# One more key tile of the attention weights turned by DMA instead of TensorE, with the order of the work around it changed

## The edit

Eight key tiles go by DMA instead of seven, so the half buffers are 1024 columns wide instead of 896, and five tiles are transposed by TensorE. The short last tile moves from position 5 to position 3, the first tile by DMA from position 3 to position 4, and one score from position 9 to position 10. ScalarE writes the high half of the fourth query tile at position 11, behind two copies, instead of at position 8. On GpSimd, the short filling of the last tile now stands ahead of the low half of that query tile, and on VectorE the copies' differences stand ahead of the halves. In the output stage the broadcasts of the inverse sums have two slots instead of three, and two of the early scalings come at other positions.

```diff
-    ND = 7
+    ND = 8
     NP = NT - ND
     DW = ND * P
-    P_AT = (0, 1, 2, 5, 8, 11)
-    P_TILES = (7, 8, 9, 12, 10, 11)
+    P_AT = (0, 1, 2, 3, 8)
+    P_TILES = (8, 9, 10, 12, 11)
...
-    AT = {0: 1, 3: 2, 6: 3, 9: 0}
-    TURN_AT = {2: 3, 5: 4, 8: 5, 10: 0, 11: 1, 12: 2}
+    AT = {0: 1, 3: 2, 6: 3, 10: 0}
+    TURN_AT = {0: 3, 5: 4, 10: 0, 11: 1, 12: 2}
+    EXP_AT = {2: 1, 5: 2, 8: 3}
+    HI_AT = {2: 1, 11: 3}
+    FREES_BANK = (NP - TB, NP - TB, NP, TB, TB)
...
             if pos == 9 and after:
+                repeat_tail(pool, i, u + 1, 3)
                 halves_lo_pool(pool, i, u + 1, 3)
-                repeat_tail(pool, i, u + 1, 3)
...
-            if pos in (2, 5, 8) and after:
-                exp(act, i, u + 1, TURN_AT[pos] - 2)
+            if pos in EXP_AT and after:
+                exp(act, i, u + 1, EXP_AT[pos])
...
-            if pos in (2, 8) and after:
-                halves_hi_act(act, i, u + 1, TURN_AT[pos] - 2)
+            if pos in HI_AT and after:
+                halves_hi_act(act, i, u + 1, HI_AT[pos])
...
+            if pos in TURN_AT and exists(i, turn(u, pos)[0]):
+                split_p(i, *turn(u, pos))
             if pos in (0, 6) and after:
                 halves_lo_dve(dve, i, u + 1, 0 if pos == 0 else 2)
-            if pos in TURN_AT and exists(i, turn(u, pos)[0]):
-                split_p(i, *turn(u, pos))
...
-            pe.wait_ge(pT_lo_done, done(step - TB))
+            pe.wait_ge(pT_lo_done, done(step - FREES_BANK[n]))
...
-    EARLY_SCALED = {(-2, 4): 0, (-1, 1): 1, (-1, 5): 2}
+    EARLY_SCALED = {(-2, 4): 0, (-2, 8): 1, (-1, 1): 2}
     AHEAD_O = LEAD + 2
-    IR = 3
+    IR = 2
...
-        if (u, pos) == (3, 0):
+        if (u, pos) == (3, 1):
```

More of the change, by code:

```diff
@@ L1965, in attention @@
     TRIPS = UNITS // BODY
-    ND = 7
+    ND = 8
     NP = NT - ND
     DW = ND * P
-    P_AT = (0, 1, 2, 5, 8, 11)
-    P_TILES = (7, 8, 9, 12, 10, 11)
+    P_AT = (0, 1, 2, 3, 8)
+    P_TILES = (8, 9, 10, 12, 11)
     TAIL_AT = P_TILES.index(NT - 1)
     D_AT = [pos for pos in range(NT) if pos not in P_AT]
-    AT = {0: 1, 3: 2, 6: 3, 9: 0}
-    TURN_AT = {2: 3, 5: 4, 8: 5, 10: 0, 11: 1, 12: 2}
-    assert NP * BODY % RING == 0 and NP * BODY % TB == 0 and KP == NT * P and len(P_AT) == NP
+    AT = {0: 1, 3: 2, 6: 3, 10: 0}
[3 more added lines that the diff above has]
+    FREES_BANK = (NP - TB, NP - TB, NP, TB, TB)
+    assert NP * BODY % RING == 0 and NP == 5 and TB == 3 and KP == NT * P and len(P_AT) == NP
     ends = [0, KP, KP + NT * HD, KP + NT * HD + 2 * QW]
@@ L1997, in attention @@
     pT_dma = [chip.at(f"pT_dma{s}", [P, 2 * ND, QW], place, F16) for s, place in enumerate((46976, 16768))]
-    o_sb = chip.at("o_sb", [P, 2, QW], 20352)
+    o_sb = chip.at("o_sb", [P, 2, QW], 20864)
     t_min = chip.small("t_min", [P, 2 * QT])
@@ L2004, in attention, with t_bank @@
     low_rows = chip.small("low_rows", [P, 2])
-    def t_bank(m):
-        return psum[:, SB + m % TB, :]
+    def t_bank(n):
+        return psum[:, SB + n % TB, :]
     mask_in, k_in, q_in, v_in = (sem(name) for name in ("consts_in", "k_in", "q_in", "v_in"))
@@ L2439, in split_p @@
             act.wait_ge(pv_done, done(pv_before(i, u, n)))
-            act.copy(pT_hi[:, m % RING], t_bank(m)).then_inc(pT_hi_act, 1)
+            act.copy(pT_hi[:, m % RING], t_bank(n)).then_inc(pT_hi_act, 1)
             if n == TAIL_AT:
@@ L2520, in split_p @@
             r = slice(0, 96 if n == TAIL_AT else P)
-            dve.tensor_tensor(pT_lo[r, m % RING], t_bank(m)[r], pT_hi[r, m % RING], ALU.subtract).then_inc(pT_lo_done, 1)
+            dve.tensor_tensor(pT_lo[r, m % RING], t_bank(n)[r], pT_hi[r, m % RING], ALU.subtract).then_inc(pT_lo_done, 1)
         def invert(i, u):
@@ L2578, in transpose_p @@
         def transpose_p(i, u, n):
-            m, step, kt = NP * u + n, turn_step(i, u, n), P_TILES[n]
+            step, kt = turn_step(i, u, n), P_TILES[n]
             if n == 0:
@@ L2583, in transpose_p @@
                 pe.wait_ge(tail_done, done(tile(i, u, QT - 1)))
-            pe.wait_ge(pT_lo_done, done(step - TB))
+            pe.wait_ge(pT_lo_done, done(step - FREES_BANK[n]))
             for j in range(QT):
-                last = pe.transpose(t_bank(m)[:, P * j:P * (j + 1)], p_sb[u % 2][:, j, P * kt:P * (kt + 1)], ident)
+                last = pe.transpose(t_bank(n)[:, P * j:P * (j + 1)], p_sb[u % 2][:, j, P * kt:P * (kt + 1)], ident)
             last.then_inc(pT_done, 1)
@@ L2671, in output_and_experts @@
     EARLY_LOADS = (2, 6, 10)
-    EARLY_SCALED = {(-2, 4): 0, (-1, 1): 1, (-1, 5): 2}
+    EARLY_SCALED = {(-2, 4): 0, (-2, 8): 1, (-1, 1): 2}
     AHEAD_O = LEAD + 2
-    IR = 3
+    IR = 2
     w_raw = raw[:, 0:WR * 2 * D].rearrange("p (r h n) -> p r h n", r=WR, h=2)
-    inv_b = chip.at("inv_b", [P, IR, W], 50560)
+    inv_b = chip.at("inv_b", [P, IR, W], 51072)
     o_raw = raw[:, WR * 2 * D:WR * 2 * D + OR * W].rearrange("p (r n) -> p r n", r=OR)
```

## What the kernel has to compute

```python
# B, S, D = 4, 256, 512; keys: 1601 per batch; H, KVH, HD = 32, 8, 128
scores = einsum('bhqd,bhkd->bhqk', q, k) / sqrt(HD) + mask
probs  = softmax(scores, axis=-1)
out    = einsum('bhqk,bhkd->bhqd', probs, v)
x      = layernorm(x + out.transpose(0, 2, 1, 3).reshape(B * S, H * HD) @ Wo.T)
```

## Where the time went without the edit

| | |
|---|---|
| time, median of 3 | 2413.64 us (2413.25 to 2417.11) |
| the profiled execution's own time, its span | 2416.38 us, 2414.6 us |
| TensorE busy | 2368.8 us (98%) |
| VectorE, ScalarE, GpSimd busy | 1896.5 us (79%), 1601.2 us (66%), 1556.4 us (64%) |
| share of the chain that ended last | TensorE 73%, GpSimd 8%, DMA 4% |
| waits of TensorE, 1000 to 2300 us: for `pT_lo`, for `o_sb`, for the DMA transposes | 5.3 us, 5.0 us, 2.3 us |
| idle time of ScalarE before it writes `halves`, for a DMA transpose, same stretch | 33.3 us (even units) and 59.3 us (odd units) |
| idle time of GpSimd before `scale_o`, for the attended values, same stretch | 30.9 us |

### Its profile

The page is one execution under the profiler, slowest core; times in us unless marked ns, Lnnn a source line. Parts: engine busy times, 40 slices in busy tenths (PEclk is TensorE's granted clock), DMA queues, the critical chain, the costliest instruction groups (busy, mean ns, idle before and its releaser), DMA issues.

```text
span 2414.6 us, 46127 instructions
## 1 busy us (share of the span) xinstructions
PE 2368.8 (98%) x12414; PEld 1661.2 (69%) x12414; DVE 1896.5 (79%) x3219; ACT 1601.2 (66%) x3248; POOL 1556.4 (64%) x1429
## 2 busy tenths in 40 slices
PE   9999999999999999999999999999999999998998
PEld 8878888888888887555555555555555555556787
DVE  5899999996865436778888888888878888885764
ACT  3187777777652556777777878787787777874221
POOL 0077877877640235877877777777777877756552
PEclk9999999999999999999999999999999999999999
DMA  6334434434364446878777777878787777769663
GB/s 232 118 104 122 129 97 121 130 99 119 119 201 136 144 148 203 188 168 185 172 188 170 189 178 187 189 171 189 171 196 182 175 189 173 189 138 298 200 193 99
DMA packets 773631, 398.45 MB, mean 165 GB/s; under 512 B 493264, under 2 KB 728912, under 8 KB 773552
## 3 DMA queue, kind: packets, MB, share of 16 engines
q1 hardware_dynamic: 773552, 397.52, 63.2%
HBM read 183.85 MB, written 96.11 MB: 116 GB/s over the span
## 4 chain that ended last, share of the span: by engine, by line
PE 73%; POOL 8%; issue 7%; DMA 4%; ACT 3%; SPq 2%; DVE 2%; POOLq 0%; ACTq 0%; DVEq 0%
PE banks L206 20%; PE banks L208 20%; PE banks L207 20%; PE banks L2586 6%; PE banks L1137 4%; POOL v_sb L830 2%; SPq L2196 1%; POOL rstd L810 1%; ACT k_sb L914 1%; PE banks L436 1%; ACT square L904 1%; DMA pT_dma<-halves 1%; POOL s_lo L827 1%; POOL c_lo L802 1%; POOL u L830 1%
## 5 line engine op out<-in xcount | busy, mean ns | idle before, releaser
L1058 DVE TENSOR_SCALAR_CACHE_REDUCE flags<-abs_s,thr 128x1376 bf16<-128x1376 f32 x256 | 403.7, 1643 | 1.1
L2521 DVE TENSOR_TENSOR pT_lo<-banks,pT_hi 128x512 f16<-128x512 f32 (+1 forms) x384 | 258.4, 685 | 170.6 <-ACT pT_hi L2440 169.3
L206 PE MATMUL banks<-k_hi,q_hi 128*128 128x416 f16 (+1 forms) x1024 | 340.5, 333 | 1.1 <-DVE t_half L2481 1.1
L208 PE MATMUL banks<-k_hi,q_lo 128*128 128x416 f16 (+1 forms) x1024 | 340.5, 332 | 0.0
L207 PE MATMUL banks<-k_lo,q_hi 128*128 128x416 f16 (+1 forms) x1024 | 340.5, 332 | 0.0
L2440 ACT CAST pT_hi<-banks 128x512 f16<-128x512 f32 x384 | 218.1, 584 | 155.0 <-PE banks L2586 153.4
L2481 DVE CUSTOM_DVE_ANT_0 p_odd<-banks,minus_mask,guard_scalars 128x832 f32<-128x832 f32 x256 | 266.1, 1076 | 0.3 <-issue 0.3
L2481 DVE CUSTOM_DVE_ANT_0 p_even<-banks,minus_mask,guard_scalars 128x832 f32<-128x832 f32 x256 | 266.0, 1076 | 0.0
L2411 ACT ACTIVATE p_even<-p_even,t_min 128x1601 f32<-128x1601 f32 x128 | 209.4, 1636 | 4.4 <-DVE t_min L2485 1.4
L2411 ACT ACTIVATE p_odd<-p_odd,t_min 128x1601 f32<-128x1601 f32 x128 | 209.1, 1634 | 1.3 <-DVE t_min L2485 0.4
L914 ACT ACTIVATE k_sb<-banks,rstd 128x128 f32<-128x128 f32 x392 | 106.7, 384 | 111.6 <-POOL rstd L810 111.6
(11 more groups left out here) (287 smaller groups left out, 6687.5 us busy)
## 6 DMA issues: line engine op xcount, KB each, us to landing
raw<-keys SPq DMA_DIRECT2D x32, 800.5 KB, 4.5
keys<-kT_sb SPq DMA_DIRECT2D x50, 512.0 KB, 4.7
values<-v_sb SPq DMA_DIRECT2D x50, 512.0 KB, 3.0
raw<-values SPq DMA_DIRECT2D x32, 768.0 KB
queries<-qT_sb SPq DMA_DIRECT2D x64, 256.0 KB, 2.7
raw<-queries SPq DMA_DIRECT2D x32, 512.0 KB, 5.2
r_sb<-query_roots SPq DMA_DIRECT2D x32, 512.0 KB, 6.4
attended<-o_sb SPq DMA_DIRECT2D x128, 128.0 KB, 1.9
```

The lines of the kernel that those rows point to most:

```text
L206: pe.matmul(out, a_hi, b_hi, start=start, stop=False)
L208: return pe.matmul(out, a_lo, b_hi, start=False, stop=stop)
L1058: bits.done(dve.tensor_scalar(flags[:, tt % 2], abs_s[:, tt], thr[:, tt:tt + 1].bitcast(F32), 0.0, ALU.is_lt, ALU.add, accum_out=out[:, tt ...
L2521: dve.tensor_tensor(pT_lo[r, m % RING], t_bank(m)[r], pT_hi[r, m % RING], ALU.subtract).then_inc(pT_lo_done, 1)
```

## Expected

TensorE was taken to set the attention's time. The terms -27.5 (transposes), -4 (shorter waits) and +12 (waits for DMA) summed to -19.5 us, so 2394 us, range 2383 to 2420; chances 0.68 faster, 0.12 the same, 0.20 slower.

## Timing with the edit

The edit cost 1.0% of the run time.

| | before | after |
|---|---|---|
| executions | 2413.25 to 2417.11 us | 2434.34 to 2442.95 us |
| ratio after to before, 95% interval | | 1.0100 (1.0078 to 1.0122) |
| span of the execution shown here | 2414.6 us | 2431.9 us |
| attention, first to last `o_sb` | 1203.8 us | 1213.4 us |
| last stage, first to last product with `o_hi` | 202.5 us | 211.8 us |

The changed kernel is slower, by about 24 us. One more execution of it, in which the matmuls were slower from end to end (580 ns against 333 for a score, 4912.04 us in all), is left out, and the trace of the changed kernel shown here is of a further execution, which took 2433.67 us.

The account below looks back on a forecast made before the run.

Parts of the forecast that it names:

- TensorE's gain: In the attention, one tile of four transposes less per unit, 0.43 us each, gives back 27.5 us over 64 units.
- shorter waits for ScalarE's and VectorE's copies: In the attention, part of TensorE's 10.3 us of waits for `pT_lo` and `o_sb` should go, counted as 4 us.
- The cost by DMA: In units that also load keys or values, TensorE waits for transposes: 0.2 us in the mean of 64, 12 us in all.
- a slack of 1.9 us: At the first product by DMA, low half there at about 1613.1, asked for at 1615.04 us; slack expected nearly used up.
- The premise behind it: In the attention, TensorE sets the time: it hardly waits, and the other engines fit beside it.
- a gain to be had: ScalarE no longer waits 2.57 us for a DMA before the fourth query tile's half while copies are due; within the 4 us.
- the inverse sums' two slots at zero: In the output stage, the inverse sums' slots count as nothing, since GpSimd waited there for the attended values.
- the strongest way to slower: Transposes, one buffer for second and fourth query tile, become the limit: 0.7 us per unit, 45 us, 2427 us; slower 0.20.

## Looking back

### Why the prediction was wrong

**The outcome.** Faster by 19.5 us was forecast, at 2394 us with 2420 us as the upper end; the changed kernel took 2434 to 2443 us and is 1% slower. The main cause is the width of what is turned by DMA. With the operations on the halves and the transposes kept seven tiles wide, and everything else as changed, the kernel took 2400.25 us, 0.9931 of the kernel before (it leaves out the eighth tile's own weights and multiplies the seventh tile's twice, so TensorE's work is the same); eight tiles wide cost 36.7 us in the attention (1176.7 to 1213.4 us). The second cause is the last stage, about 10 us.

**TensorE's gain was nearly right.** A transposed tile costs 0.43 us of its time, 27.5 us over 64 units, and 4 us more were counted for shorter waits for ScalarE's and VectorE's copies. With the new order and the narrow transposes the attention was 1176.7 us against 1203.8 before: 27.1 us less, of 31.5 counted. TensorE's waits for these copies (`pT_lo`, `o_sb`) fell too, from 10.3 to 1.4 us in that kernel. That the whole still comes so near to the 27.5 us of the tile alone is partly luck.

**The cost by DMA was the step that failed, by its size.** The prediction named a slack of 1.9 us at the first product by DMA, used up by larger halves and a later start, and put the cost at 12 us. It measured 36.7. The prediction sized one arrival at TensorE against one deadline, but TensorE's waits for transposes hold only a part of the loss: 20.6 us in the changed kernel, 4.5 with the narrow transposes. The premise behind it, that TensorE sets the time and the other engines fit beside it, no longer held: TensorE's share of the chain that ended last fell from 73 to 51% (such shares are rough: it was 83% in the kernel before with the two slots). The reading that fits is that the engines that prepare a unit wait for each other in a circle about as long as the unit: the fourth tile's high half on ScalarE, its low half on GpSimd, then the first tile's halves on GpSimd and VectorE, SyncE's transposes and loads, the landing of the second tile's transpose, and ScalarE's next half into the same buffer. A delay in such a circle would not be absorbed by slack at one point; it would return in every unit. The circle is read from the trace; no run shows it by itself. No single engine beside TensorE was full (GpSimd, VectorE and ScalarE were busy for 968, 969 and 928 of the 1213 us).

What the width costs is shown in two parts. The wider operations added about 0.10 us on ScalarE, 0.25 and 0.10 us on GpSimd and 0.15 us on VectorE. Those alone, with narrow transposes, cost 19.9 us, and the wider transposes (the DMA engines 85.5% busy where narrow ones left them at 79.4%, a median landing of 3.2 us against 2.9) the other 16.8 us. The unit took 19.1 us in the mean before, 18.7 with everything narrow in the new order, and 19.3 as changed.

**The signs stood on another engine.** TensorE's own wait for transposes was 2.3 us before, in the whole trace, and looked like room. ScalarE waited 92.9 us for the same transposes, 1.5 us at a time, and the prediction used that only as a gain to be had. Most of it did go with ScalarE's new place. But its waits in the new order, eight and then seven tiles wide (total, times, longest), show the buffer getting short:

```profile
ACT halves L2300 <- DMA pT_dma<-halves: 58.3, 60, 2.4
```

```profile
ACT halves L2302 <- DMA pT_dma<-halves: 22.1, 37, 1.8
```

**Keeping the inverse sums' two slots at zero was wrong too.** GpSimd did wait for the attended values in the last stage, as the prediction said, and from this it took a lost slot to cost nothing. But SyncE works through its list in order: with two slots it waits for a scaling before each broadcast, and the load of the next attended values stands behind that broadcast, so the wait comes back to GpSimd. With this part alone put into the kernel before (two slots, and the early scalings at their new places), SyncE's wait for scalings rose from 27.1 to 117.4 us and GpSimd's for attended values from 51.3 to 91.1, the last stage went from 202.5 to 213.2 us, and the kernel took 2427.69 us, 1.0037 of before. About 4.6 of these 10.7 us, by estimate, are a slower clock: after TensorE's two longest waits of the stage, 4.78 and 4.39 us, the granted clock was 0.52 and 0.57 in stretches of 6.5 and 4 us, near the 1.2 GHz level, and products started 0.43 us apart instead of 0.23. Before the change the longest wait ahead of the same products was 1.61 us and the clock stayed at 1.00. The two slots come with the width: the eighth tile takes the place in SBUF where the third slot lay.

**The sum by the traces**: -27.1 for TensorE's work and the new order, +19.9 for the wider operations, +16.8 for the wider transposes, +9.3 in the last stage, together +18.9 us; the span grew from 2414.6 to 2431.9, 17.3 us, the rest being in the ends of the trace. The traced execution of the changed kernel took 2433.67 us, the least of all; over all, the kernel is about 24 us slower, and where the other 7 us lie no trace shows.

**What the strongest way to slower said** was near the truth for the attention: the transposes, with one buffer for the second and fourth tile, as the limit, and 0.7 us lost in each unit. Measured were 36.7 us over 64 units, 0.57 us each, about half of them by the operations that fill the buffer. It had no loss in the last stage.

**The order of the work was not at fault.** With the fourth tile's high half put back to position 8 the changed kernel took 2463.98 us, with VectorE's old order 2463.64 us, each some 24 us more. The other moves were not taken back one by one; all of them together stand in the kernel with seven tiles, which was the fastest.

**Open** is which station of the circle decides. A move of SyncE's loads behind the second tile's transposes was expected to shorten it and made the kernel slower (2469.75 us), because the loads then held the third tile's transposes, and GpSimd waited 106.1 us for those. That SyncE's order of issue limits both buffers fits this, but a kernel with more buffers, or with the loads on another queue, wasn't tried.

The Trainium skill, in "VectorE: DVE Perf Modes", section "The three transpose paths", has a 128 by 128 transpose in bf16 at 390 ns on TensorE and 1309 ns by the DMA's crossbar, and its section "Rules for kernel authors" puts TensorE first where PSUM will do as the destination. The runs here agree on the choice, by another measure than the time of one transpose: taking the tile off TensorE, with the new order, was worth 27.1 us in the attention, and bringing it by DMA cost 36.7 us.

### What to carry to other kernels

When work moves from the busiest engine to a path of several engines and a DMA, look for a circle through a shared buffer, and compare its length with the period, rather than only the slack at the point where the busiest engine takes over. Read the helper engines' waits for that buffer too: here ScalarE's grew from 22.1 to 58.3 us with the width, and TensorE's from 4.5 to 20.6. And look at what the moved work takes in SBUF from other stages: a ring with one slot less, behind an engine that issues in order, can cost a good part of the saving (here about 10 of 27 us).

### What was not expected of the hardware

GpSimd, VectorE and ScalarE grew with the width almost in proportion (GpSimd's low half from 1.89 to 2.14 us, 13% for 14% more columns), but SyncE's issue of a transpose hardly did: 1227 ns in the median for 896 columns and 1245 for 1024. Eight such issues are near 10 us of a unit of 19, so SyncE is more than half taken by starting transposes, at either width.
